# One-sided lagged products, with 36 band loads an image in place of 8

### Which function is being tuned?

```python
def _L0_conv_ref(feature, conv_w, conv_b):
    K = 5
    PAD = K // 2
    EPS = 1e-12
    b, c, h, w = feature.shape
    norm = jnp.sqrt(jnp.sum(feature * feature, axis=1, keepdims=True))
    fn = feature / jnp.maximum(norm, EPS)
    fp = jnp.pad(fn, ((0, 0), (0, 0), (PAD, PAD), (PAD, PAD)))
    corr = jnp.stack([jnp.sum(fp[:, :, r:h + r, cc:w + cc] * fn, axis=1) for cc in range(K) for r in range(K)], axis=1)
    cat = jnp.concatenate([feature, corr], axis=1)
    y = jnp.einsum('oc,bchw->bohw', conv_w, cat) + conv_b[None, :, None, None]
    return jax.nn.relu(y)
...
x = x + _L0_conv_ref(_gn(x), L0_conv_conv_w, L0_conv_conv_b)
x = x + _L1_conv_ref(_gn(x), ...)   # in-projection, depthwise taps, selective scan in a permuted order, out-projection
x = x + _L2_conv_ref(_gn(x), L2_conv_weight, L2_conv_bias)
x = x + _L3_conv_ref(_gn(x), L3_conv_weight, L3_conv_bias)
```

### What was edited?

The window of a tile is now the tile's own 128 tokens and the 66 after them: 194 columns, and 128 for the last tile. The windows are stored to DRAM skewed, so that line j holds the products of token j with its lags 0 to 193. Taps with a lag of zero or more come from the token's own line. A tap with a negative lag comes from the line of the earlier token, one element from each line: for the tap rows -2 and -1 five single elements a token, for row 0 two. A band of zero lines lies before the first token; it is written once, at the start, from an SBUF area that the sync engine stores after GpSimd has cleared it, and the first use of that area by ScalarE waits for this store. An image has 36 band loads: for each tile one of 2 x 5 contiguous elements a token, two of five single elements, one of two single elements, and for each pair of tiles one of three contiguous elements. Two memsets an image remain of five.

```diff
-WIN = 2 * P
-PITCH = WIN + 4
+WIN = P + REACH
+LINE = 2 * P
...
-        gram_ps = lambda t: ps[gram_bank[t // 2]][:, (t % 2) * WIN:(t % 2 + 1) * WIN]
+        gram_ps = lambda t: ps[gram_bank[t // 2]][:, (t % 2) * HALF // 2:(t % 2) * HALF // 2 + WIN]
+        gram_cols = lambda t: min(WIN, N - t * P)
...
-        d_gram = nc.dram_tensor("d_gram", (NT, P, PITCH), F32, kind="Internal").ap()
+        d_gram = nc.dram_tensor("d_gram", (1, (N + REACH) * LINE), F32, kind="Internal").ap()
+        d_line = d_gram.offset + REACH * LINE
...
+            eng.dma_start(bass.AP(d_gram.tensor, d_gram.offset, [[REACH * LINE // P, P], [1, REACH * LINE // P]]), zero_lines).then_inc(s["pad_out"], 16)
...
                 def band_in(pair):
 
                     wait(eng, f"gram_out{pair}", m, 16)
+                    both = corr_tok[:, 2 * pair:2 * pair + 2, :]
+                    at = lambda t, shift: d_line + t * P * LINE + shift
+                    back = LINE - 1
                     for t in (2 * pair, 2 * pair + 1):
-                        band = bass.AP(d_gram.tensor, d_gram.offset + t * P * PITCH, [[PITCH + 1, P], [W, 5], [1, 5]])
-                        eng.dma_start(corr_tok[:, t, :].rearrange("p (r c) -> p r c", r=5), band).then_inc(s["gram_in"], 16)
+                        taps = corr_tok[:, t, :].rearrange("p (r c) -> p r c", r=5)
+                        ahead = bass.AP(d_gram.tensor, at(t, W - 2), [[LINE, P], [W, 2], [1, 5]])
+                        eng.dma_start(taps[:, 3:5, :], ahead).then_inc(s["gram_in"], 16)
+                        for r, n in ((0, 5), (1, 5), (2, 2)):
+                            behind = bass.AP(d_gram.tensor, at(t, (r * W - REACH) * back), [[LINE, P], [back, n]])
+                            eng.dma_start(taps[:, r, 0:n], behind, allow_slow_non_contiguous=True).then_inc(s["gram_in"], 16)
+                    ahead = bass.AP(d_gram.tensor, at(2 * pair, 0), [[LINE, P], [P * LINE, 2], [1, 3]])
+                    eng.dma_start(both[:, :, 12:15], ahead).then_inc(s["gram_in"], 16)
 
                 for pair in range(NT // 2):
                     wait(eng, "gram_ev", m, 2 * pair + 2)
-                    eng.dma_start(d_gram[2 * pair:2 * pair + 2].rearrange("t p w -> p t w"),
-                                  gram[:, 2 * pair:2 * pair + 2, :]).then_inc(s[f"gram_out{pair}"], 16)
+                    skewed = bass.AP(d_gram.tensor, d_line + 2 * pair * P * LINE, [[LINE - 1, P], [P * LINE, 2], [1, WIN]])
+                    eng.dma_start(skewed, gram[:, 2 * pair:2 * pair + 2, :]).then_inc(s[f"gram_out{pair}"], 16)
...
-                a, z = (64 if t == 0 else 0), (WIN - 64 if t == NT - 1 else WIN)
+                n = gram_cols(t)
                 wait(eng, "gram_mm", m, (t | 1) + 1)
-                eng.tensor_copy(gram[:, t, 2 + a:2 + z], gram_ps(t)[:, a:z]).then_inc(s["gram_ev"], 1)
+                eng.tensor_copy(gram[:, t, 0:n], gram_ps(t)[:, 0:n]).then_inc(s["gram_ev"], 1)
...
-                    a, z = (64 if t == 0 else 0), (WIN - 64 if t == NT - 1 else WIN)
-                    tok, win = slice(t * P, (t + 1) * P), slice(t * P - 64 + a, t * P - 64 + z)
+                    n_cols = gram_cols(t)
+                    tok, win = slice(t * P, (t + 1) * P), slice(t * P, t * P + n_cols)
```

More of the change, by code:

```diff
@@ L148, in build @@
                 for h in range(HEADS)]
-        gram = rows[:, 0:NT * PITCH].rearrange("p (t w) -> p t w", t=NT)
-        near = rows[:, NT * PITCH:NT * (PITCH + 2 * REACH + 1)].rearrange("p (t j) -> p t j", t=NT)
+        gram = rows[:, 0:NT * WIN].rearrange("p (t w) -> p t w", t=NT)
+        near = rows[:, NT * WIN:NT * (WIN + 2 * REACH + 1)].rearrange("p (t j) -> p t j", t=NT)
         near_shifts = bass.AP(near.tensor, near.offset, [list(near.ap[0]), [2 * REACH + 1, NT], [W, 5], [1, 5]])
-        factors = rows[:, NT * (PITCH + 2 * REACH + 1):NT * (PITCH + 2 * REACH + 1) + 2 * NT * TAPS] \
+        factors = rows[:, NT * (WIN + 2 * REACH + 1):NT * (WIN + 2 * REACH + 1) + 2 * NT * TAPS] \
             .rearrange("p (a t k) -> p a t k", a=2, t=NT)
@@ L167, in build @@
         tmp = work2[:, 0:3 * HALF].rearrange("p (b n) -> p b n", b=3)
+        zero_lines = work2[:, 0:REACH * LINE // P]
         diag_room = scan_tmp[:, NT * 96:NT * 96 + 2 * P].rearrange("p (b n) -> p b n", b=2)
@@ L210, in build @@
                    gram_mm=NT, gram_d=NT, norm_t=1, norm_max=2, norm_pow=2, norm_row=1, norm_out=16, norm_in=16, norm_m=2, gram_ev=NT,
-                   gram_pad=5, gram_out0=16, gram_out1=16, gram_out2=16, gram_out3=16, gram_in=16 * NT, corr_msk=1, corr_t=2, corr_cp=2, corr_lo=2,
+                   gram_pad=2, gram_out0=16, gram_out1=16, gram_out2=16, gram_out3=16, gram_in=16 * 36, corr_msk=1, corr_t=2, corr_cp=2, corr_lo=2,
                    l0_done=8, l0_evac=8, l0_add_pool=4, l0_add_dve=4, in_done=24, in_evac=24, out_done=8, out_evac=8, out_add=8,
@@ L299, in _ @@
             weights("in")
-            eng.wait_ge(s["pad_zero"], 1)
+            eng.wait_ge(s["pad_zero"], 2)
             eng.dma_start(bass.AP(d_norm.tensor, d_norm.offset, [[N + REACH, 2], [1, REACH]]), zero_pad).then_inc(s["pad_out"], 16)
+            eng.dma_start(bass.AP(d_gram.tensor, d_gram.offset, [[REACH * LINE // P, P], [1, REACH * LINE // P]]), zero_lines).then_inc(s["pad_out"], 16)
             eng.dma_start(w_dbc[:, :, :], d["wdbct"].rearrange("(k p) o -> p k o", p=P)).then_inc(s["rest_in"], 16)
@@ L312, in _ @@
             weights("L3")
-            eng.wait_ge(s["pad_out"], 16)
+            eng.wait_ge(s["pad_out"], 32)
             def correlation(m):
-                wait(eng, "gram_pad", m, 5)
+                wait(eng, "gram_pad", m, 2)
                 def band_in(pair):
                     wait(eng, f"gram_out{pair}", m, 16)
+                    both = corr_tok[:, 2 * pair:2 * pair + 2, :]
+                    at = lambda t, shift: d_line + t * P * LINE + shift
+                    back = LINE - 1
                     for t in (2 * pair, 2 * pair + 1):
-                        band = bass.AP(d_gram.tensor, d_gram.offset + t * P * PITCH, [[PITCH + 1, P], [W, 5], [1, 5]])
-                        eng.dma_start(corr_tok[:, t, :].rearrange("p (r c) -> p r c", r=5), band).then_inc(s["gram_in"], 16)
+                        taps = corr_tok[:, t, :].rearrange("p (r c) -> p r c", r=5)
[6 more added lines that the diff above has]
+                    eng.dma_start(both[:, :, 12:15], ahead).then_inc(s["gram_in"], 16)
                 for pair in range(NT // 2):
                     wait(eng, "gram_ev", m, 2 * pair + 2)
-                    eng.dma_start(d_gram[2 * pair:2 * pair + 2].rearrange("t p w -> p t w"),
-                                  gram[:, 2 * pair:2 * pair + 2, :]).then_inc(s[f"gram_out{pair}"], 16)
+                    skewed = bass.AP(d_gram.tensor, d_line + 2 * pair * P * LINE, [[LINE - 1, P], [P * LINE, 2], [1, WIN]])
+                    eng.dma_start(skewed, gram[:, 2 * pair:2 * pair + 2, :]).then_inc(s[f"gram_out{pair}"], 16)
                     if pair:
@@ L367, in _ @@
             eng.memset(zero_pad, 0.0).then_inc(s["pad_zero"], 1)
+            eng.memset(zero_lines, 0.0).then_inc(s["pad_zero"], 1)
             eng.memset(minus_half, -0.5).then_inc(s["half_in"], 1)
@@ L381, in pads @@
             def pads(m):
[L383 to L386, removed]
+                eng.memset(gram[:, NT - 1, P:WIN], 0.0).then_inc(s["gram_pad"], 1)
                 eng.memset(corr3[:, :, :, TAPS:], 0.0).then_inc(s["gram_pad"], 1)
@@ L1027, in diagonal_of @@
                     wait(eng, "gram_d", m, t - 1)
-                eng.tensor_tensor_reduce(diag_room[:, t % 2, :], gram[:, t, 2 + 64:2 + 64 + P], ident, 1.0, 0.0,
+                eng.tensor_tensor_reduce(diag_room[:, t % 2, :], gram[:, t, 0:P], ident, 1.0, 0.0,
                                          ALU.mult, ALU.add, square[:, 0, t:t + 1]).then_inc(s["gram_d"], 1)
@@ L1051, in corr_factors @@
                 wait(eng, "norm_m", m, 2)
-                wait(eng, "gram_in", m, 16 * NT)
+                wait(eng, "gram_in", m, 16 * 36)
                 TT(corr3[:, :, :, 0:TAPS], corr_tok.unsqueeze(2).broadcast_to([P, NT, 3, TAPS]),
@@ L1457, in gram_of @@
                 for t in range(NT):
-                    a, z = (64 if t == 0 else 0), (WIN - 64 if t == NT - 1 else WIN)
-                    tok, win = slice(t * P, (t + 1) * P), slice(t * P - 64 + a, t * P - 64 + z)
+                    n_cols = gram_cols(t)
+                    tok, win = slice(t * P, (t + 1) * P), slice(t * P, t * P + n_cols)
                     for k in range(KC):
                         for n, (l, r) in enumerate(((a_hi, a_hi), (a_hi, a_lo), (a_lo, a_hi))):
-                            ins = mm(gram_ps(t)[:, a:z], l[:, k, tok], r[:, k, win], k == 0 and n == 0, k == KC - 1 and n == 2)
+                            ins = mm(gram_ps(t)[:, 0:n_cols], l[:, k, tok], r[:, k, win], k == 0 and n == 0, k == KC - 1 and n == 2)
```

### Where does the old version spend its time?

The page is one execution under the profiler, slowest core; times in us unless marked ns, Lnnn a source line. Parts: engine busy times, 40 slices in busy tenths (PEclk is TensorE's granted clock), DMA queues, the critical chain, the costliest instruction groups (busy, mean ns, idle before and its releaser), DMA issues.

```text
span 1875.5 us, 23630 instructions
## 1 busy us (share of the span) xinstructions
PE 1730.7 (92%) x8573; PEld 946.8 (50%) x8573; DVE 1098.3 (59%) x2170; ACT 859.9 (46%) x1045; POOL 416.1 (22%) x425
## 2 busy tenths in 40 slices
PE   2678999998999999999999999999999999999998
PEld 2244554545545555455545555455554555545543
DVE  5678576544754567526765357654475456752565
ACT  3346353462445533554344635355245553345432
POOL 0403312033011330122210331103301133113220
PEclk9889999999999999999999999999999999999999
DMA  6202310134101331112211331013410133112201
GB/s 210 71 1 82 120 49 20 45 96 135 28 22 44 110 113 38 46 62 85 90 32 46 96 121 39 13 47 96 135 37 23 41 103 110 38 46 72 85 30 45
DMA packets 120600, 127.57 MB, mean 68 GB/s; under 512 B 51859, under 2 KB 101075, under 8 KB 120478
## 3 DMA queue, kind: packets, MB, share of 16 engines
q1 hardware_dynamic: 106430, 90.59, 15.6%
q0 software_dynamic: 12288, 34.68, 5.6%
q10 hardware_dynamic: 1760, 0.71, 0.1%
HBM read 65.94 MB, written 60.01 MB: 67 GB/s over the span
## 4 chain that ended last, share of the span: by engine, by line
PE 54%; DVE 17%; issue 10%; ACT 8%; DMA 7%; POOL 3%; SPq 1%; ACTq 0%; DVEq 0%; POOLq 0%
PE bank L1424 52%; DMA rows<-d_scan 3%; POOL d_scan L428 3%; DVE bn L830 2%; ACT buf_a L530 1%; DMA x_odd<-in_x 1%; ACT work L533 1%; ACT work L568 1%; DMA d_scan<-rows,rank 1%; DMA x_even<-in_x 1%; DVE buf_a L902 1%; DVE gate L1172 1%; DMA a_col<-in_alog_col 1%; DVE mv L1303 1%; PE bank L1570 1%
## 5 line engine op out<-in xcount | busy, mean ns | idle before, releaser
L1424 PE MATMUL bank<-buf_a,win_hi 128*128 128x512 f16 x1536 | 459.6, 381 | 15.9 <-DVE buf_a L902 8.3
L1424 PE MATMUL bank<-buf_b,w_hi 128*128 128x512 f16 x960 | 287.7, 381 | 9.0 <-DVE buf_b L902 8.1
L1424 PE MATMUL bank<-buf_a,win_lo 128*128 128x512 f16 x768 | 292.6, 381 | 0.0
L1424 PEld LDWEIGHTS bank<-buf_a,win_hi 128*128 128x128 f16 x1536 | 148.9, 98 | 204.9 <-issue 25.6
L1424 PE MATMUL bank<-gate,w_out 128*128 128x512 f32 x512 | 229.4, 595 | 9.4 <-DVE gate L1174 9.4
L428 POOL DMA_INDIRECT d_scan<-rows,rank x128 | 127.3, 995 | 353.1 <-DVE rows L1149 308.6
L1424 PE MATMUL bank<-buf_b,w_lo 128*128 128x512 f16 x480 | 183.4, 382 | 0.0
L1424 PE MATMUL bank<-buf_a,w_hi 128*128 128x512 f16 x576 | 175.3, 386 | 1.4 <-DVE x_odd L1091 1.4
L445 POOL DMA_INDIRECT rows<-d_y,rank x128 | 124.6, 974 | 148.8 <-DMA d_y<-buf_b 108.5
L1424 PEld LDWEIGHTS bank<-buf_b,w_hi 128*128 128x128 f16 x960 | 93.7, 99 | 120.1 <-DVE buf_b L902 10.2
L1424 PEld LDWEIGHTS bank<-gate,w_out 128*128 128x128 f32 x512 | 93.4, 190 | 112.7 <-issue 97.8
(11 more groups left out here) (224 smaller groups left out, 2806.2 us busy)
## 6 DMA issues: line engine op xcount, KB each, us to landing
rows<-d_scan SPq DMA_DIRECT2D x16, 1092.0 KB, 5.8
d_y<-buf_b SPq DMA_DIRECT2D x64, 256.0 KB, 2.1
d_gram<-rows SPq DMA_DIRECT2D x32, 260.0 KB, 2.6
x_even<-in_x SPq DMA_DIRECT2D x16, 512.0 KB, 5.7
x_odd<-in_x SPq DMA_DIRECT2D x16, 512.0 KB, 5.1
out_x<-x_even SPq DMA_DIRECT2D x16, 512.0 KB, 2.8
out_x<-x_odd SPq DMA_DIRECT2D x16, 512.0 KB, 2.7
rows<-d_norm SPq DMA_DIRECT2D x8, 532.0 KB, 3.9
```

The lines of the kernel that those rows point to most:

```text
L1424: return eng.matmul(out, lhsT, rhs, start=start, stop=stop, skip_group_check=True, **kw)
```

### How long did it take before?

| | us |
|---|---|
| median of 3 runs (lowest, highest) | 1884.13 (1879.43, 1888.62) |
| the profiled execution, its own time | 1877.26 |
| its span in the trace | 1875.5 |
| TensorE matmul busy, share of the span | 1730.7 (92%) |
| TensorE weight loads busy, overlapping the matmuls | 946.8 (50%) |
| VectorE busy | 1098.3 (59%) |
| band loads (64), from issue to landing, median | 2.4 |
| loads of the norms around a token (8), from issue to landing, median | 3.9 |

### What happened to the run time?

The edit cost 2.1% of the run time.

The changed kernel takes 1920.1 us (median of 10 runs, 1915.27 to 1931.29), the kernel before 1881.55 us in its 10 runs (1878.58 to 1888.62). The ratio is 1.0208, 95% interval 1.0187 to 1.023: slower by 2.1%, 38.6 us. The profiled execution of the changed kernel took 1924.96 us (span 1923.2), that of before 1877.26, so the two traces differ by 47.7 us, a little more than the medians. VectorE's and ScalarE's busy times hardly moved (1092.2 and 860.1 us); TensorE's did not fall either (1732.2 us against 1730.7), though its products did less.

What follows compares the result with a forecast made beforehand. TensorE, nearly always busy, was taken to bound the kernel at the change. The terms summed as 1884 - 7 (narrower products) + 28 (loop waits) + 10 (first image) = 1915 us, range 1885 to 1975.

Steps and rivals of the forecast that it cites:

- The queue is late, and TensorE pays for it: Sync engine's loads in the loop: norms' store 2.5 us late or more; TensorE waits 4 us a round, 28 us in all.
- The forecast's own rows: Profile rows for loads, norms and transposes in the loop: TensorE waits 1.5 us or more in each of 7 rounds.
- The price of a load: Band loads on the queue: 1.28 ns a piece, from four loads of 2560 pieces in 3.28 us.
- the forecast's 20 us for an image: Band loads of one image: 15360 pieces, most of 4 bytes, in 36 issues take about 20 us.
- The forecast's strongest case for no loss: Band loads issue at 0.5 us for 640 pieces, queue done before 1621, no new loop wait; time about 1876 us.
- Image 0: First image's factors, no slack: some 20 us of issue in place of 6.6 adds about 10 us.
- The narrow products: Lagged products on TensorE: 1.8 us an image less, half counting; 0.9 us for 8 images, 7 us gained.
- the terms 10, 28 and -7: Summed in us onto 1884: first image's late norms 10, TensorE's waits in 7 rounds 28, narrower products -7.

### Why the forecast held, and which of its steps did not

**The main cause.** The change makes the kernel 38.6 us slower (1920.1 against 1881.55 us, ratio 1.0208) because the sync engine's queue takes 21 to 22 us in each round of the loop over the images to issue 36 small loads, and the store and reload of the norms stand behind them in that queue. In the last such round of the profiled execution the norms' row was ready at 1661.98 us and its store was issued at 1666.78; the factors on VectorE waited 3.73 us for the reload, and TensorE waited 4.27 us for the taps that it transposes, where it had waited 0.52 us. With eight loads an image and everything else of the change kept (the taps with a negative lag left out) the kernel took 1877.75 us, against 1878.38 of the kernel before (ratio 0.9996). With all 36 loads and all their pieces kept and only the norms put on ScalarE's queue it took 1886.32 us (1.0051).

**The queue is late, and TensorE pays for it: held, with luck in the size.** The forecast put the last load 8 us later than before. It was 9.6 us later, 18.2 us after the start of layer 2 and not 8.7. From the start of layer 2 to the transposes of the taps, the mean of the seven rounds went from 21.50 to 25.18 us, 3.7 us. The forecast's own rows gave a wait of 1.5 us or more; it took 4 us a round because scattered pieces of 4 bytes might be dearer. They were not. The wait grew because the norms' store went out 4.8 us later, counted from the start of layer 2, where 2.5 us or more were forecast.

**The price of a load: the step that failed.** The forecast priced the loads by their pieces (contiguous runs of elements), 1.28 ns each, from four loads that were issued in a row. Most of the price goes by the load. Nine loads with 3840 pieces took 4.68 us, nine with 1536 pieces 4.22 us, five with 3840 pieces 3.03 us: an estimate from these is 0.43 us a load and 0.2 ns a piece. That the forecast's 20 us for an image came out (20.3 us for image 0) is luck: loads and pieces grew together (8 to 36, 5120 to 15360), and the row it was read from, 3.28 us for four loads, is 1 us more than this price gives, for a reason that no run shows. The runs part the two. With three loads of single elements put into one (some taps read from other lines), 20 loads and the same 15360 pieces an image, the kernel took 1884.34 us (1.0038); with all 36 loads but 6144 pieces it took 1896.28 us (1.0101). So pieces are cheap but not free: with the fewer pieces the queue took 19.3 and not 21.6 us a round, and where it has no slack this was worth 21 of the 39 us. The forecast's strongest case for no loss supposed that pieces issue as fast as in a lone load, so that the queue is done before the norms are ready. It was wrong for the same reason: the loads were in fact issued at some 0.5 us each, and 36 of them are still over 18 us.

**Image 0: held, a little small.** For the first image, where no other work hides the queue, ten microseconds were forecast from 20 us of issue in place of 6.6. The queue took 20.3 us from the first load to the last and not 6.6, VectorE's wait for the norms grew from 10.1 to 23.1 us, and the first transposes moved from 69.13 to 81.63 us, 12.5 us. It is also what is left over when the rest is mended: with 20 loads they stood at 74.99 us and the kernel was 6 us slower, with the norms on another queue at 76.76 and 8 us slower.

**The narrow products: sized rightly for each round, but not seen in the time.** The forecast took 0.9 us for each image, half of the 1.8 us that it gave the products, since the wait ahead of layer 2 takes the other half. The stretch from the first product to layer 2 went from 11.11 to 10.21 us, just that. (The products save 2.2 us an image in the timeline: the forecast left out that the last tile narrows to 128 columns, in the half that does not count.) But with eight loads, where only the narrow products are left to act, the kernel is not faster (ratio 0.9996, 0.998 to 1.0012), so that a gain of 7 us did not show. The wait ahead of layer 2 had grown from 0.97 to 2.23 us. In three of its seven rounds TensorE's clock then fell: the granted clock was 0.66 over the first 5 us of layer 2, and layer 2 took 1.65 us longer, 5 us in all against the 6.3 saved. Useless products put into that wait brought it down to 0.88 us, and layer 2 took 21.4 us in every round. Over the profiled executions of all kernels, the clock fell there in 8 of 35 rounds with a wait of 2.1 to 2.2 us and in none of 14 with 0.8 to 1.0 us. That points to a link and does not prove it, for the rounds are few, and in the changed kernel itself, with the same 2.2 us, the clock fell there in none of seven. With the wait filled the time was still 1878.48 us (0.9994, 0.9979 to 1.0009), and in its trace other waits of 2.6 and 3.1 us stood in the scan in two rounds. So it stays open whether the saving is worth anything at all here; if so, it is 0.2% at most. The Trainium skill, "TensorE: Matmul & The Clock Gate", Part 1, gives two states of the clock gate on that engine, 1.2 and 2.4 GHz. The timeline agrees: behind the wait a pair of 512-column products took 1.06 us and a few products later 0.60 us. A granted clock of 0.66 over 5 us is a mean over both.

**The clock behind the long wait: not in the forecast.** After the 4.27 us wait for the taps the granted clock was 0.74 over 6.65 us, where the kernel before had 1.00. It fell there in all seven rounds (0.63 to 0.74), and the two sets of transposes of a round stood 5.0 us apart and not 3.5: another 1.5 us a round, 10 us in all. With the norms on another queue the wait was 0.51 us in that round and the clock 1.00.

**The sum.** 12.5 (image 0) + 7 x 3.7 (from layer 2 to the transposes) + 7 x 1.5 (clock) - 7 x 0.9 (products; image 0's are in the 12.5) = 43 us, of the 47.7 us between the two traces. Of the rest, 2.9 us lie between the second transposes and the next products, over seven rounds, and 1.4 us behind the last. The medians differ by 38.6 us. The forecast's loss of 31 us had the terms 10, 28 and -7 for image 0, the wait and the products. What it lacked is the clock, 10 us. Its number, 1915 us, comes closer to 1920.1 than its terms do to the trace, in part by luck: the medians differ by less than the traces, and it started from 1884 us, the median of three runs, where ten gave 1881.55.

### What carries over to other kernels?

Price a set of small DMAs first by their number on the queue that issues them, about half a microsecond each here, and look at what stands behind them in that queue: a tiny transfer that the critical path needs does better on another queue, as here (31 of 39 us came back). Fewer columns on TensorE are worth only what the next engine lets through: of 2.2 us saved an image 0.9 us reached layer 2, and the rest became a longer wait. After a long wait, look at the granted clock as well as at the wait.

### What did the runs show of the hardware?

- The sync engine issued loads of 128 to 1536 pieces at nearly one price: 0.43 us a load and 0.2 ns a piece, an estimate from nine loads with 3840 pieces (4.68 us), nine with 1536 (4.22 us) and five with 3840 (3.03 us). A load of 1536 pieces held the queue 0.47 us, and the load of 256 pieces behind it 0.73 us. From issue to landing, loads of 640 single elements of 4 bytes took 2.3 us, those of 640 pieces of 20 bytes 2.4 us.
- Behind waits of 3.6 to 4.7 us TensorE's clock fell in each of seven rounds. Ahead of layer 2 it fell in 8 of 35 rounds with a wait of 2.1 to 2.2 us, and in none of 14 with one of 0.8 to 1.0 us. Which rounds it strikes changed between kernels.
- 194-column products follow each other after (4.17 - 0.25) / 47 = 83 ns (48 of them in 4.17 us, a single one 0.25 us), where the forecast had read 87 ns for 192 columns from groups of twelve. The Trainium skill, "TensorE: Matmul & The Clock Gate", Part 1, has for back-to-back matmuls at full clock a start-to-start of N / 2.4 GHz and about 2.5 ns, an estimate of 83.3 ns for 194 columns. The trace agrees.
